# Half of the first expert's weights asked for when the dispatch begins, and the second expert's W1 loaded into the queries' room

**Trace summary.** One profiled execution on the slowest core, in us unless ns is written; L12 is line 12 of the kernel. 1 busy time (PEld: TensorE's weight loads), 2 busy tenths in 40 slices (PEclk: granted clock), 3 DMA queues, 4 the chain that ended last, 5 costly groups with the idle time before them and its releaser, 6 DMA issues. The chain is left out here.

```text
span 3363.0 us, 55148 instructions
## 1 busy us (share of the span) xinstructions
PE 3018.8 (90%) x19298; PEld 1694.9 (50%) x19298; DVE 1852.8 (55%) x2243; ACT 1063.6 (32%) x2518; POOL 957.7 (28%) x626
## 2 busy tenths in 40 slices
PE   7997799999999999999999769999999777787788
PEld 6886333333333333333333658888888342332355
DVE  4332778788787878788783335555554510000038
ACT  3222143444444444434444223333333100110113
POOL 0000544545444444445455012222222000000013
PEclk9998699999999999999999879999999898888879
DMA  4455412121221212121210311221111669999945
GB/s 151 150 195 192 98 51 68 51 67 55 55 67 48 68 45 67 51 63 55 52 32 4 120 54 63 70 70 62 62 62 63 238 263 420 420 421 420 420 163 162
DMA packets 182366, 440.56 MB, mean 131 GB/s; under 512 B 17598, under 2 KB 52056, under 8 KB 157609
## 3 DMA queue, kind: packets, MB, share of 16 engines
q1 hardware_dynamic: 175209, 427.29, 36.8%
q10 hardware_dynamic: 6976, 10.75, 0.9%
HBM read 353.84 MB, written 83.89 MB: 130 GB/s over the span
## 5 line engine op out<-in xcount | busy, mean ns | idle before, releaser
L703 ACT ACTIVATE B_e<-B_pS 128x512 f32<-128x512 f32 (+3 forms) x1280 | 617.8, 533 | 888.3 <-PE B_pS L804 454.3
L544 POOL TENSOR_TENSOR B_em<-B_e,B_mask 128x1024 f32<-128x1024 f32 (+1 forms) x320 | 670.2, 2095 | 748.0 <-ACT B_e L703 711.3
L607 DVE TENSOR_REDUCE B_mx<-B_pM 128x4 f32<-128x2048 f32 (+2 forms) x299 | 588.9, 1969 | 39.7 <-PE B_pM L763 20.9
L801 PE MATMUL B_pS<-B_qs,B_ks 128*128 128x512 f32 (+3 forms) x1280 | 503.9, 446 | 31.2 <-issue 20.6
L600 DVE SCALAR_TENSOR_TENSOR B_em<-B_mask,B_e 128x1024 f32<-128x1024 f32 (+1 forms) x320 | 350.8, 1097 | 261.7 <-PE B_pN L831 260.0
L801 PEld LDWEIGHTS B_pS<-B_qs,B_ks 128*128 128x128 f32 x1280 | 227.5, 192 | 351.6 <-issue 227.0
L819 PE MATMUL B_pD<-B_e,B_tiny 128*32 128x512 f32 (+3 forms) x2560 | 309.5, 556 | 0.0
L825 PE MATMUL B_pD<-B_em,B_ones 128*32 128x512 f32 (+3 forms) x2560 | 300.3, 542 | 0.0
L831 PE MATMUL B_pN<-B_em,B_v 128*32 128x512 f32 (+3 forms) x2560 | 293.7, 531 | 0.0
L2025 PE MATMUL E_pI<-ring,hT 128*32 128x512 f32 x1024 | 182.6, 807 | 102.9 <-DMA ring<-in_L_ffn_e_W_dram 57.7
L1948 DVE TENSOR_TENSOR E_ug<-E_pT,bT 128x32 f32 x32 | 6.1, 192 | 445.7 <-PE E_pT L2035 444.1
(11 more groups left out here) (286 smaller groups left out, 4813.8 us busy)
## 6 DMA issues: line engine op xcount, KB each, us to landing
ring<-in_L_ffn_e_W_dram SPq DMA_DIRECT2D x128, 1024.0 KB, 21.9
ring<-in_L_ffn_e_Wg_dram SPq DMA_DIRECT2D x64, 1024.0 KB, 23.6
B_qs<-q_hi SPq DMA_DIRECT2D x64, 256.0 KB, 5.0
B_ks<-k_hi SPq DMA_DIRECT2D x64, 256.0 KB, 4.0
A_xin<-in_x_dram SPq DMA_DIRECT2D x10, 1024.0 KB, 13.4
E_xq<-xT_sc ACTq DMA_DIRECT2D x18, 512.0 KB, 10.2
ring<-x_sc SPq DMA_DIRECT2D x36, 256.0 KB, 2.7
qc<-in_x_dram SPq DMA_DIRECT2D x34, 256.0 KB, 2.8
```

Of the source, the lines that this page charges most:

```text
L544: nc.gpsimd.tensor_tensor(em[:, f % SLOTS_EM, DVE_HEADS:, w0:], e[:, f % SLOTS_E, DVE_HEADS:, w0:], mask[:, DVE_HEADS:, u0:u0 + BLK - w0], ...
L607: nc.vector.tensor_reduce(mx[:, :, qt, c], pM[:, :, 0:w], AX.X, ALU.max).then_inc(max_taken, 1)
L703: nc.scalar.activation(e[:, f % SLOTS_E, h, w0:], pS[:, h % SBANKS, w0:], ACT.Exp, scale=SCALE).then_inc(exp_ready, 1)
L801: last = nc.tensor.matmul(pS[:, h % SBANKS, w0:], ks[:, kb // NT, h, kb % NT * P:(kb % NT + 1) * P], qs[:, qb, h, w0:], start=True, stop=( ...
```

**Starting point.**

- time, median of 3 runs: 3361.23 us (3355.61 to 3366.0)
- the profiled execution: 3364.78 us, span 3363.0 us
- PE busy: 3018.8 us (90%)
- DVE / ACT / POOL busy: 1852.8 / 1063.6 / 957.7 us
- data moved by DMA: 440.56 MB, mean 131 GB/s
- DMA rate in the slices of the experts phase: 420 to 421 GB/s

**Task.**

```python
q = broadcast(slot_query, (B, NS, D))                      # NS = 16 slots, one for each expert
o = q + mha(q, x, x, d_Wq, ..., d_Wo, d_bo)                # "dispatch": each slot attends to all tokens
h = layernorm(o, e_ln_g, e_ln_b)                           # (B, E, 1, D)
u = silu(einsum('besd,edf->besf', h, e_W1) + e_b1)         # F = 2048
g = silu(einsum('besd,edf->besf', h, e_Wg) + e_bg)
y = einsum('besf,efd->besd', u * g, e_W2) + e_b2           # "experts"
o = o + y
out = x + mha(x, o, o, c_Wq, ..., c_Wo, c_bo)              # "combine"
```

**Modification.** In the dispatch, 6 of the first expert's 12 pieces are asked for at once, behind Wv and Wo, and the other 6 go one behind each of the token chunks 2 to 7. When all chunks are mixed and the softmax totals taken, 3 pieces of the second expert's W1 are asked for, and the fourth when the product with Wo is done; they go to `second`, the upper half of the columns of `qc`, which receives queries only from the ninth expert on. In the experts phase, the ring's W1 room is filled with the third expert's W1 as soon as the first expert's W1 is used, and the second expert's turn of the loop then asks for no W1. TensorE's first pair of experts stands outside the loop, since one of them reads `second`.

```diff
--- before.py
+++ after.py
@@ -1562,7 +1562,13 @@
         eng.dma_start(dst, src).then_inc(loaded[n], 16)
 
 
-def dispatch(nc, sem, s_sc, dqb, spare, xn_sc, slot_query, Wv, bv, Wo, bo, ln_g, ln_b, b1, bg, W1, Wg, W2, ring, piece_loaded, o, hT, bT):
+def load_second(eng, second, loaded, W1, pieces):
+
+    for k in pieces:
+        eng.dma_start(second[:, k, :], W1[1, k * P:(k + 1) * P, :]).then_inc(loaded, 16)
+
+
+def dispatch(nc, sem, s_sc, dqb, spare, xn_sc, slot_query, Wv, bv, Wo, bo, ln_g, ln_b, b1, bg, W1, Wg, W2, ring, piece_loaded, second, second_loaded, o, hT, bT):
 
 
 
@@ -1644,10 +1650,17 @@
                 sp.dma_start(rows[:, n, :], src.partition_broadcast(R)).then_inc(rows_loaded, 16)
             sp.dma_start(wv[:, :, :], Wv.rearrange("(k p) n -> p k n", p=P)).then_inc(weights_loaded, 16)
             sp.dma_start(wo[:, :, :], Wo.rearrange("(k p) n -> p k n", p=P)).then_inc(weights_loaded, 16)
+            ahead = PIECES - (CHUNKS - 2)
+            load_expert(sp, ring, piece_loaded, 0, W1, Wg, W2, range(ahead))
             for n in range(2, CHUNKS):
                 sp.wait_ge(mixed, n - 1)
                 tokens(n)
-                load_expert(sp, ring, piece_loaded, 0, W1, Wg, W2, range(2 * (n - 2), 2 * (n - 1)))
+                load_expert(sp, ring, piece_loaded, 0, W1, Wg, W2, [ahead + n - 2])
+            sp.wait_ge(mixed, CHUNKS)
+            sp.wait_ge(total_ready, B)
+            load_second(sp, second, second_loaded, W1, range(KD - 1))
+            sp.wait_ge(made, nth["out"] + 1)
+            load_second(sp, second, second_loaded, W1, [KD - 1])
 
         @block.gpsimd
         def _(pool):
@@ -1850,7 +1863,7 @@
     return weights, tiles, bo, bias
 
 
-def experts(nc, sem, W1, Wg, W2, b2, xT_sc, c_Wq, c_bq, ring, piece_loaded, o, hT, bT, qc, o2, c_Wk, c_bk, c_Wv, c_bv, c_Wo, c_bo,
+def experts(nc, sem, W1, Wg, W2, b2, xT_sc, c_Wq, c_bq, ring, piece_loaded, second, second_loaded, o, hT, bT, qc, o2, c_Wk, c_bk, c_Wv, c_bv, c_Wo, c_bo,
             x2_sc, operands_loaded, tile_loaded):
 
 
@@ -1905,16 +1918,23 @@
         def _(sp):
             sp.dma_start(rows[:, :][0:NS, :], b2).then_inc(small_loaded, 16)
             sp.dma_start(rows[:, :][NS:R, :], b2).then_inc(small_loaded, 16)
-            with sp.Fori(1, NS) as e:
-                sp.wait_ge(inner_made, 2 * e - 1)
-                carry(sp, sp_carried)
-                load_expert(sp, ring, piece_loaded, e, W1, Wg, W2, range(0, KD))
+            def refill(e, first):
+
+                if first is not None:
+                    sp.wait_ge(inner_made, 2 * e - 1)
+                    carry(sp, sp_carried)
+                    load_expert(sp, ring, piece_loaded, first, W1, Wg, W2, range(0, KD))
                 sp.wait_ge(inner_made, 2 * e)
                 carry(sp, sp_carried)
                 load_expert(sp, ring, piece_loaded, e, W1, Wg, W2, range(KD, 2 * KD))
                 sp.wait_ge(y_done, e)
                 carry(sp, sp_carried)
                 load_expert(sp, ring, piece_loaded, e, W1, Wg, W2, range(2 * KD, PIECES))
+
+            refill(1, 2)
+            refill(2, None)
+            with sp.Fori(3, NS) as e:
+                refill(e, e)
             weights, tiles, bo, bias = combine_room(ring)
             sp.wait_ge(inner_made, 2 * NS - 1)
             for dst, src in zip(weights, (c_Wk, c_Wv, c_Wo)):
@@ -2006,7 +2026,7 @@
                 nc.tensor.matmul(pY[c * R:(c + 1) * R, :], vT[:, 0, :, :].rearrange("p b s -> p (b s)"), zero[:, :], start=True, stop=False,
                                  tile_position=(0, c * R), skip_group_check=True)
             def queries(u, e, g):
-                pe.wait_ge(q_taken, 2 * e)
+                at_least(pe, q_taken, 2 * e)
                 for mm in range(2):
                     m = 2 * g + mm
                     for k in range(KD):
@@ -2014,21 +2034,30 @@
                                                 start=(k == 0), stop=(k == KD - 1))
                 last.then_inc(q_made, 1)
 
-            with pe.Fori(0, NS // 2) as i:
+            def inner_products(e, n):
+
+                at_least(pe, inner_taken, 2 * e)
+                apart = n == 0 and isinstance(e, int) and e == 1
+                if apart:
+                    pe.wait_ge(second_loaded, 16 * KD)
+                for k in range(KD):
+                    piece = second[:, k, :] if apart else ring[:, n * KD + k, :]
+                    if not apart:
+                        pe.wait_ge(piece_loaded[n * KD + k], 16 * (e + (n == 1 or (isinstance(e, int) and e == 0))))
+                    for c in range(CF):
+                        last = nc.tensor.matmul(pI[c * R:(c + 1) * R, n, :], hT[:, k, :], piece[:, c * BLK:(c + 1) * BLK],
+                                                start=(k == 0), stop=(k == KD - 1), tile_position=(0, c * R))
+                last.then_inc(inner_made, 1)
+
+            def pair(i):
                 for u in range(2):
                     e = 2 * i + u
                     for n in range(2):
-                        pe.wait_ge(inner_taken, 2 * e)
-                        for k in range(KD):
-                            pe.wait_ge(piece_loaded[n * KD + k], 16 * (e + 1))
-                            for c in range(CF):
-                                last = nc.tensor.matmul(pI[c * R:(c + 1) * R, n, :], hT[:, k, :], ring[:, n * KD + k, c * BLK:(c + 1) * BLK],
-                                                        start=(k == 0), stop=(k == KD - 1), tile_position=(0, c * R))
-                        last.then_inc(inner_made, 1)
+                        inner_products(e, n)
                     pe.wait_ge(small_loaded, 64)
                     pe.wait_ge(xq_loaded[u], 16 * (i + 1))
                     queries(u, e, 0)
-                    pe.wait_ge(ug_ready, e)
+                    at_least(pe, ug_ready, e)
                     pe.wait_ge(inner_taken, 2 * e + 2)
                     for n in range(2):
                         for j in range(NT):
@@ -2045,6 +2074,10 @@
                                                     ring[:, 2 * KD + c, j * D:(j + 1) * D], start=False, stop=False,
                                                     tile_position=(0, c * R), skip_group_check=True)
                     last.then_inc(y_done, 1)
+
+            pair(0)
+            with pe.Fori(1, NS // 2) as i:
+                pair(i)
             for c in range(CF):
                 last = nc.tensor.matmul(pY[c * R:(c + 1) * R, :], zero[:, 0:R], zero[:, :], start=False, stop=True,
                                         tile_position=(0, c * R), skip_group_check=True)
@@ -2345,13 +2378,14 @@
             hT = sb("hT", [P, KD, R])
             bT = sb("bT", [P, 2, NS, NT, CF])
             piece_loaded = [nc.alloc_semaphore(f"piece_loaded{n}") for n in range(PIECES)]
+            second, second_loaded = qc[:, :, B * T // 2:], nc.alloc_semaphore("second_loaded")
             operands_loaded = nc.alloc_semaphore("operands_loaded")
             tile_loaded = [nc.alloc_semaphore(f"tile_loaded{s}") for s in range(NT)]
             phase(dispatch, slot_scores, dqb, spare, xn_sc, ffn("slot_query"), ffn("d_Wv"), ffn("d_bv"), ffn("d_Wo"), ffn("d_bo"),
                      ffn("e_ln_g"), ffn("e_ln_b"), ffn("e_b1"), ffn("e_bg"), ffn("e_W1"), ffn("e_Wg"), ffn("e_W2"),
-                     ring, piece_loaded, o, hT, bT)
+                     ring, piece_loaded, second, second_loaded, o, hT, bT)
             phase(experts, ffn("e_W1"), ffn("e_Wg"), ffn("e_W2"), ffn("e_b2"), xT_sc, ffn("c_Wq"), ffn("c_bq"),
-                    ring, piece_loaded, o, hT, bT, qc, o2, ffn("c_Wk"), ffn("c_bk"), ffn("c_Wv"), ffn("c_bv"), ffn("c_Wo"), ffn("c_bo"),
+                    ring, piece_loaded, second, second_loaded, o, hT, bT, qc, o2, ffn("c_Wk"), ffn("c_bk"), ffn("c_Wv"), ffn("c_bv"), ffn("c_Wo"), ffn("c_bo"),
                     x2_sc, operands_loaded, tile_loaded)
             phase(combine, o2, qc, ring, operands_loaded, tile_loaded, x2_sc, out)
 
```

**Outcome.** Change in run time: -0.31%.

| | before | after |
|---|---|---|
| median of 12 runs | 3361.73 us (3355.61 to 3366.0) | 3352.19 us (3345.16 to 3355.42) |
| ratio after / before | | 0.9969, 95% interval 0.9961 to 0.9978 |
| span of the profiled execution | 3363.0 us | 3353.6 us |
| from VectorE's copy of hT to its sum into `o` (the experts) | 488.68 us | 478.85 us |
| from TensorE's first transposes of the dispatch to the copy of hT | 93.60 us | 93.30 us |

A forecast was written before the change was run, and what follows sets the result against it. The prediction took the experts phase to be bound by the rate at which weights arrive, 420 GB/s. Its terms, 10.0 + 2.6 - 0.6 = 12 us, taken from 3361 us gave 3349 us, range 3342 to 3358.

The forecast's parts named there:

- main term: Experts phase: its length is bytes over rate, so moving out 4.19 MB at 420 GB/s saves 10.0 us.
- the rival: Experts phase: TensorE's head start and an earlier request give the gain, not bytes; loading again stays about 3352 us; no chance given.
- the moved pieces cost nothing where they went: Stretch from 2709 to 2738 us: queues move only 76 GB/s, so the second expert's W1 lands there at no cost.
- The term of the mixing: Dispatch: one piece behind each chunk removes 2.6 us of TensorE waits, less 0.6 us kept for chunk 2.
- The sum: Whole kernel: 10.0 + 2.6 - 0.6 = 12 us saved, from 3361 to 3349 us.
- the way to a slower kernel: Experts loop: TensorE fetches loop code while queues are full; one 22.1 us stall gives 3371 us; chance of slower 0.06.

**Why the prediction was right in its main term and a little high in its sum.**

**The main cause: four transfers of 1 MB left the stretch in which the weights arrive at full rate.** Between 2798 and 3180 us the DMA engines are busy throughout and move 420 to 421 GB/s, before and after, and TensorE waits about 100 us in the experts phase for pieces of the ring. The prediction took the length of that phase for bytes over rate, and this held. The second expert's W1 is 4 x 1.049 = 4.19 MB, at 420 GB/s 10.0 us; the experts phase became 9.83 us shorter (488.68 to 478.85 us). With only the second expert's W1 moved, and the order of the first expert's loads left as before, it was 478.93 us, and the kernel took 3354.08 us in the median, beside 3363.45 us before. When the same pieces were loaded a second time inside the phase, with nothing reading the copy and everything else of the change kept, the length went back to 489.19 us with four pieces and to 483.27 us with two, and with four the kernel took as long as before the change (ratio 1.0001, 0.999 to 1.0013). Executions that move the same bytes in the phase differ by at most 1.0 us in it. This also rules out the rival, that TensorE's head start or the earlier request for the third expert's W1 gives the gain: both stayed when the pieces were loaded a second time. The Trainium skill, "DMA: Bandwidth & Descriptors", section "Where 436 GB/s comes from", puts the ceiling of the 16 ports of the on-chip memory, through which a core's DMA engines write, at 435 GB/s. The 420 to 421 GB/s held in this trace are 97% of it; that it is this ceiling which limits them, no run here shows.

**That the moved pieces cost nothing where they went** held as far as the traces show. They were put beside the serial chain behind the mixing, in which the queues had been idle (1 GB/s between 2708 and 2729 us). With only the second expert's W1 moved, the product with Wv took 4.24 us while the queues moved 282 GB/s beside it, the same as with nothing beside it. With all four asked for only behind the product with Wo, as late as 2724.5 us, the experts phase was still 479.19 us.

**The term of the mixing was mis-sized in what it leaves at the end.** The prediction took 2.6 us of waits for token chunks out and kept 0.6 us for a late chunk 2, together 2.0 us, and put the cost of a slower chain behind the mixing at nothing. Of the waits, those behind chunk 2 went: 96 of the products run in one piece of 41.8 us. The one for chunk 2 was 1.2 us, not 0.6 (0.5 to 2.1 us in the six profiled executions with this order of loads). From the second chunk to the end of the mixing 53.49 us became 51.70 us, 1.8 us less. But in this execution the granted clock was 0.50, the lower level of 1.2 GHz, from about 2709.5 to 2716.4 us, in the chain behind the mixing; the transposes there took 3.29 us instead of 2.63 and the product with Wv 5.75 us instead of 4.24. The dispatch as a whole was only 0.3 us shorter (93.60 to 93.30 us). With the order of the loads alone changed, two executions of one kernel had a dispatch of 90.97 us (clock 1.00 in that product) and 93.06 us (0.65), so the clock takes the gain back in some executions and not in others, and loads beside the chain are not needed for it. The clock also moves the dispatch where no wait is taken away: with only the second expert's W1 moved it was 92.33 us, 1.3 us less than before, with all 2.7 us of waits for chunks still in it. In the timed runs the order of the loads alone gave nothing that can be measured: ratio 0.999 (0.9977 to 1.0003), an interval in which 2 us would be hidden as well.

**The sum** was 12 us, and 9.5 us were measured by the medians; the ratio of 0.9969 (0.9961 to 0.9978) is 10.4 us, 7.4 to 13.1. In the profiled executions the experts give 9.8, the dispatch 0.3, and the phases ahead of them, which the change does not touch, take 0.5 us more, the combine 0.2 us more, together 9.4.

**What the prediction named as the way to a slower kernel,** a stall of TensorE for the code of the loop while the queues are full, did not happen: the last product of the pair outside the loop begins at 2774.57 us and takes 3.64 us, and the first group of the loop begins at 2778.03 us.

**What to carry to other kernels.**

Where a phase runs at the full rate of the transfers, look for a neighbouring phase with idle queues and for room that is free until late; what was loaded there shortened the full phase here by its bytes over the rate (9.8 us for 4.19 MB at 420 GB/s). To tell bytes from an earlier start, load the same bytes once more without using them: if the time returns, it was the bytes. And what was gained here by taking away waits of TensorE ahead of a chain of small products was kept only where the clock in the chain stayed up, so judge such a step by the length of the whole phase, in more than one execution.

**What was not expected of the hardware.**

Six executions of five kernels were profiled in which TensorE ran the last six chunks of the mixing, over 41 us, with at most one wait of 0.3 us. In four of them the granted clock fell to 0.50 in the chain right behind it, in one it was low within the mixing and not in that chain, and in one it stayed at 1.00 from 2664 us to the end of the product with Wv. TensorE by single microseconds in the profile after:

```profile
2708.00:2709.00 1.00, 0.73 (x5) 0.50 (x6) 1.00 (x3) 0.00 (x0) 0.00 (x0) 1.00 0.82 303
2709.00:2710.00 1.00, 1.00 (x6) 0.76 (x7) 1.00 (x2) 0.00 (x0) 0.00 (x0) 0.77 1.04 442
2710.00:2711.00 1.00, 1.00 (x7) 1.00 (x6) 1.00 (x3) 0.00 (x0) 0.00 (x0) 0.50 0.97 410
...
2716.00:2717.00 1.00, 1.00 (x31) 1.00 (x30) 0.00 (x0) 0.00 (x0) 0.00 (x0) 0.81 0.06 16
2717.00:2718.00 1.00, 1.00 (x38) 1.00 (x35) 0.00 (x0) 0.00 (x0) 0.00 (x0) 1.00 0.00 0
```

The clock fell while TensorE was busy again, behind one gap of 1.1 us that ended at 2708.26 us, and stayed down for about 6.8 us, of which TensorE was idle for 1.1. The kernel before had the same gap of 1.1 us at this place, and waits in the mixing ahead of it, and kept 1.00. The kernel with only the order of the loads changed kept 1.00 in one execution and fell in the next, with no transfers beside it. The Trainium skill, "TensorE: Matmul & The Clock Gate", Part 1, under "What's actually happening", says that how many products at the start of one kernel run at the lower clock differs from run to run, with the gate's phase at that start. The 4.24 and 5.93 us of the same 128 products show such a difference in the middle of a kernel; whether that phase is its cause, no run here shows. What in the activity ahead of it makes the clock fall stays open here.
